# Self attention with its probabilities turned by VectorE and SBUF-to-SBUF transfers in place of TensorE transposes

## The chip, the cores and the metric

One of the eight cores of a Trainium2 chip runs the whole program. The metric is the device time of one execution in microseconds. TensorE multiplies, VectorE (DVE) and ScalarE (ACT) work on SBUF and PSUM, GpSimd (POOL) does small work and indirect transfers, SyncE (SP) issues the other transfers.

## The reference, cut to what matters

A decoder block for 4 batches of 1024 rows of 256 values, in float32: causal self attention (8 heads of 128), cross attention to 77 rows (16 heads of 16), a latent attention, and a layer of 4 experts. The change is in the first part:

```python
xn = x / jnp.maximum(l2, 1e-12) * scale_norm * gamma
qkv = jnp.einsum('bnc,fc->bnf', xn, w_qkv)
...
sim = jnp.einsum('bihd,bjhd->bhij', q, k)
sim = jnp.where(causal_mask, neg, sim)
attn = jax.nn.softmax(sim, axis=-1)
out = jnp.einsum('bhij,bjhd->bihd', attn, v)
out = out.reshape(b, n, DIM_INNER)
return jnp.einsum('bnf,cf->bnc', out, w_out)
```

## The kernel before

Every engine has its own instruction list, written out by hand in loops over batches `b`, heads `h` and tiles `t` of 128 query rows (`NT` = 8). Semaphores alone set the order between engines; within an engine the order is that of the list.

One head of self attention goes like this. TensorE projects Q and K (`project_q`, L949) and V (`project_v`, L959) from `turned_t` and the head's weights. For tile t it makes the scores against the t + 1 key blocks that the causal mask leaves (`scores`, L975); two tiles at a time have room in PSUM, so tile t + 2 waits for the exponential of tile t. VectorE takes the maximum of each row (`tile_max`, L1551 and L1555; from tile 4 on in two instructions), ScalarE the exponential with the row sums (`self_exps`, L762), VectorE multiplies with the reciprocal sum (`tile_inv`, `tile_norm`, L1561 and L1566). The products with V need the probabilities with keys on partitions. Twelve units do this: units 0 to 3 for query tiles 0 to 3 (key blocks 0 to 3), units 4 to 11 for query tiles 4 to 7 (key blocks 0 to 7). For each, TensorE transposes its blocks one by one against the identity (`turn_probs`, L990, 36 per head), ScalarE copies the result from PSUM (`take_probs`, L749), and TensorE multiplies it with V (`use_probs`, L1000). TensorE's list places the units of head h - 1 between the scores of head h (`products`), so `probs` has two buffers. VectorE copies the result of the products to `attn_t` (`take_out`, L1572).

After the last head the output projection runs over all eight heads (L934), and cross attention begins (L1094). SyncE loads each head's weights once V of the head two before is projected. The experts' stage at the end loads 128 rows at a time.

Of the kernel before, what the change touches and what calls it, by code (L numbers as in the profile page):

```python
# [22 lines left out]
ALU = mybir.AluOpType  # L23
# [3 lines left out]
P = 128  # L27
# [21 lines left out]

TURN_SELF, TURN_CROSS, TURN_CROSS_OUT, TURN_LATENT, TURN_NEXT, TURN_LATENT_OUT, TURN_GATE = range(7)  # L50
# [6 lines left out]
HALF = NT // 2  # L57

# [131 lines left out]
def decoder_block(nc, d):  # L190
    with ExitStack() as ctx:
# [53 lines left out]
        xp = sb("xp", [P, NT, D])  # L245
# [35 lines left out]
        ARENA = 29400  # L281
# [24 lines left out]
        v_rows = [r(NT, HD) for _ in range(2)]  # L306
        w_head = [r(KT, 3 * HD) for _ in range(2)]
        probs = [r(TRI[NT]) for _ in range(2)]
        probs_t = [r(BANK) for _ in range(4)]
# [27 lines left out]
        r = Region(self_end)  # L337
        over = Region(r.at)
        xk_blocks = over(KT, 2, CTX)
# [4 lines left out]
        assert over.at <= r.at + KT * T  # L344
        late_t = r(KT, T)

# [59 lines left out]
        probs_done = sem("probs_done")  # L406
        pt_done = sem("pt_done")
        pt_taken = sem("pt_taken")
# [72 lines left out]
        def _(sp):  # L481
# [19 lines left out]

            def batch_io(b):
                sp.dma_start(ctx_t[:], d["ctx"][b]).then_inc(ctx_in, 16)
                sp.dma_start(mask_u8[:], d["mask"][b].partition_broadcast(P).rearrange("p o n -> p (o n)")).then_inc(ctx_in, 16)
                sp.dma_start(mask_col[:], d["mask"][b].rearrange("o c -> c o")).then_inc(ctx_in, 16)
                for h in range(2, HEADS):

                    sp.wait_ge(v_done, b * (2 * HEADS) + 2 * (h - 1))
                    load_head(h, h % 2)
# [59 lines left out]
        def _(pool):  # L569
# [6 lines left out]
            nc.gpsimd.memset(xp[:, 0, :], 0.0).then_inc(consts_made, 1)  # L576
# [134 lines left out]
        def _(act):  # L711
# [13 lines left out]
            for b in range(0, BATCH):  # L725


                def take_qkv(h, par, qk=range(4), v=range(2)):

                    for i in qk:  # L730
                        act.wait_ge(qk_done, b * (4 * HEADS) + h * 4 + i + 1)
                        dst = (q_t if i < 2 else k_t)[par][:, (i % 2) * BANK:(i % 2 + 1) * BANK]
                        nc.scalar.activation(dst, ps[:, 4 + i % 3, :], ACT.Copy,  # L733
                                             scale=-float(HD) ** -0.5 if i < 2 else 1.0).then_inc(qk_taken, 1)
                    for i in v:
                        act.wait_ge(v_done, b * (2 * HEADS) + h * 2 + i + 1)
                        nc.scalar.activation(v_rows[par][:, 4 * i:4 * i + 4, :].rearrange("p t e -> p (t e)"),
                                             ps[:, 4 + (4 + i) % 3, :], ACT.Copy).then_inc(v_taken, 1)

                def take_probs(h, part):  # L740

                    for u in range((12 * part) // 8, (12 * (part + 1)) // 8):
                        g, kb = (0, u) if u < 4 else (1, u - 4)
                        lo = max(kb - 4 * g, 0) * P
                        act.wait_ge(pt_done, b * (HEADS * 12) + h * 12 + u + 1)
                        if u >= 4:

                            act.wait_ge(pv_done, b * (HEADS * 12) + h * 12 + u - 3)
                        nc.scalar.activation(probs_t[u % 4][:, lo:BANK], ps[:, 4 + u % 2, lo:BANK], ACT.Copy).then_inc(pt_taken, 1)  # L749

                def self_exps(h, par, before):
                    for t in range(NT):
                        if before is None and t == 2 and b > 0:
                            turn_copy(b - 1, TURN_GATE, late_t, None)
                        if before is None and t >= 2:
                            take_qkv(h + 1, 1 - par, [t - 2] if t < 6 else [], [t - 6] if t >= 6 else [])
                        if before is not None:
                            take_probs(before, t)
                        n = (t + 1) * P
                        buf = 2 * (t % 2)  # L760
                        act.wait_ge(max_done, b * (HEADS * NT) + h * NT + t + 1)
                        nc.scalar.activation(probs[par][:, TRI[t]:TRI[t] + n],  # L762
                                             ps[:, buf:buf + 2, :].rearrange("p a n -> p (a n)")[:, 0:n], ACT.Exp,
                                             bias=neg_max[:, par, t:t + 1], scale=-1.0,
                                             accum_out=row_sum[:, par, t:t + 1]).then_inc(exp_done, 1)

                take_qkv(0, 0)
                self_exps(0, 0, None)
                for i in range(0, HEADS // 2 - 1):
                    for u in range(2):  # L770
                        self_exps(i * 2 + u + 1, (u + 1) % 2, i * 2 + u)
                        take_qkv(i * 2 + u + 2, u % 2)
                self_exps(HEADS - 1, (HEADS - 1) % 2, HEADS - 2)
                for part in range(8):
                    take_probs(HEADS - 1, part)
# [85 lines left out]
        def _(pe):  # L861
# [53 lines left out]
            for b in range(0, BATCH):  # L915
# [25 lines left out]
                def project_q(h, par, which=range(4)):  # L941

                    for i in which:
                        if i == 3:

                            pe.wait_ge(qk_taken, b * (4 * HEADS) + h * 4 + 1)
                        w = (i // 2) * HD
                        for kt in range(KT):
                            last = nc.tensor.matmul(ps[:, 4 + i % 3, :], w_head[par][:, kt, w:w + HD],  # L949
# [4 lines left out]
                def project_v(h, par, which=range(2)):  # L954
                    for i in which:
                        pe.wait_ge(qk_taken, b * (4 * HEADS) + h * 4 + i + 2)
                        for t in range(4):
                            for kt in range(KT):
                                last = nc.tensor.matmul(ps[:, 4 + (4 + i) % 3, t * P:(t + 1) * P],  # L959
                                                        turned_t[:, kt, (4 * i + t) * P:(4 * i + t + 1) * P],  # L960
                                                        w_head[par][:, kt, 2 * HD:3 * HD],
# [3 lines left out]
                def scores(h, par, t):  # L965
# [4 lines left out]
                    if not isinstance(h, int) or h * NT + t >= 2:  # L970

                        pe.wait_ge(exp_done, b * (HEADS * NT) + h * NT + t - 1)
                    for c in range(0, n, BANK):
                        m = min(BANK, n - c)
                        last = nc.tensor.matmul(ps[:, buf + c // BANK, 0:m], q_t[par][:, t * P:(t + 1) * P],  # L975
                                                k_t[par][:, c:c + m], start=True, stop=True)
# [5 lines left out]
                def turn_probs(h, par, u):  # L982

                    g, kb = BLOCKS[u]
                    t0 = max(kb, 4 * g)
                    if u >= 2:
                        pe.wait_ge(pt_taken, b * (HEADS * 12) + h * 12 + u - 1)
                    pe.wait_ge(probs_done, b * (HEADS * NT) + h * NT + 4 * g + 4)
                    for t in range(t0, 4 * g + 4):
                        last = nc.tensor.transpose(ps[:, 4 + u % 2, (t - 4 * g) * P:(t - 4 * g + 1) * P],  # L990
                                                   probs[par][:, TRI[t] + kb * P:TRI[t] + (kb + 1) * P], ident[:])
                    last.then_inc(pt_done, 1)
# [1002 lines left out]
```

## Time and profile before

| | us |
|---|---|
| runs: median (lowest to highest) of 3 | 2564.5 (2548.9 to 2567.6) |
| span of the profiled execution | 2546.8 |
| TensorE busy in it | 2426.5 (95%) |
| VectorE busy | 1400.2 (55%) |
| ScalarE busy | 1063.1 (42%) |
| SyncE's transfers, share of 16 DMA engines | 5.1% |

The span runs from the first to the last instruction of one execution; the median is 17.7 us above it. Busy shares are means over stages with different limits. The chain of waits is followed back from the last instruction to whatever released each step; the busy time of a matmul overlaps with its neighbours', so times of matmuls are read from the chain.

### The profile page before, as it was taken

What the parts mean: (1) busy time and instruction counts of PE and PEld (TensorE: products, weight loads), DVE (VectorE), ACT (ScalarE), POOL (GpSimd) and SP (SyncE); (2) the same over time, 40 slices, a digit from 0 to 9 for tenths busy, and PEclk for the clock granted to TensorE, in tenths of its full rate; (3) what the DMA queues carried; (4) which work ended last, traced back from release to release, by engine and by line L of the source; (5) the groups of instructions that cost most, each with busy time, mean ns of one, the idle gap of its engine ahead of it and who ended that gap; (6) DMA issues with size and microseconds to landing.
All of it is one profiled execution on the core that took longest, in us unless ns stands there. A gap on an engine that the chain in (4) does not pass through costs nothing.

```text
span 2546.8 us, 43683 instructions
## 1 busy us (share of the span) xinstructions
PE 2426.5 (95%) x16484; PEld 1639.9 (64%) x16485; DVE 1400.2 (55%) x4188; ACT 1063.1 (42%) x2280; POOL 308.5 (12%) x418
## 2 busy tenths in 40 slices
PE   6999989999999999999999989999999999969997
PEld 4666665666666765666666665665667666559997
DVE  3444468855444467854443577844443678544443
ACT  3555234554555234554553325645453335612221
POOL 2000110111110110210100111211000111131111
PEclk9999999999999999999999999999999999979999
DMA  3000000000000000000000000000000000051111
GB/s 110 13 13 1 17 1 2 2 15 22 26 26 1 17 1 2 2 21 26 26 15 1 17 1 2 2 21 30 21 15 1 1 1 2 2 207 57 56 56 33
DMA packets 32161, 56.15 MB, mean 22 GB/s; under 512 B 7611, under 2 KB 23176, under 8 KB 31592
## 3 DMA queue, kind: packets, MB, share of 16 engines
q1 hardware_dynamic: 27224, 40.62, 5.1%
q0 software_dynamic: 4752, 13.02, 1.4%
q8 instruction: 123, 2.02, 0.3%
q14 instruction: 62, 0.51, 0.1%
HBM read 39.29 MB, written 14.32 MB: 21 GB/s over the span
## 4 chain that ended last, share of the span: by engine, by line
PE 90%; DVE 5%; ACT 3%; issue 1%; POOL 1%; DMA 0%; DVEq 0%; POOLq 0%; SPq 0%
PE ps L1295 12%; PE ps L1000 10%; PE ps L975 10%; PE ps L949 9%; PE ps L934 6%; PE ps L1325 6%; PE ps L1391 5%; PE ps L990 5%; PE ps L1405 5%; PE ps L959 4%; PE ps L1260 4%; PE ps L885 2%; PE ps L869 1%; PE ps L1126 1%; PE ps L1164 1%
## 5 line engine op out<-in xcount | busy, mean ns | idle before, releaser
L820 ACT ACTIVATE arena<-ps 128x512 f32<-128x512 f32 (+1 forms) x640 | 320.0, 552 | 272.9 <-PE ps L1295 270.1
L1295 PE MATMUL ps<-arena 32*128 32x256 f32 (+1 forms) x2560 | 387.0, 379 | 0.0
L1295 PEld LDWEIGHTS ps<-arena 32*128 32x128 f32 x2560 | 272.7, 184 | 111.8 <-issue 72.9
L1260 PE MATMUL ps<-arena 32*128 32x512 f32 (+3 forms) x1536 | 332.7, 523 | 3.9 <-ACT arena L810 3.9
L1000 PE MATMUL ps<-arena 128*128 128x512 f32 (+3 forms) x768 | 319.1, 502 | 7.6 <-ACT arena L749 3.4
L975 PE MATMUL ps<-arena 128*128 128x512 f32 (+3 forms) x768 | 290.0, 488 | 8.9 <-ACT arena L762 8.9
L749 ACT ACTIVATE arena<-ps 128x512 f32<-128x512 f32 (+3 forms) x384 | 187.7, 490 | 238.1 <-PE ps L990 234.5
L975 PEld LDWEIGHTS ps<-arena 128*128 128x128 f32 x768 | 140.4, 190 | 143.1 <-issue 124.5
L949 PE MATMUL ps<-turned_t,arena 128*128 128x512 f32 x512 | 229.2, 597 | 1.3 <-ACT turned_t L720 1.1
L1555 DVE CUSTOM_DVE_ANT_0 ps<-ps,causal_wide 128x128 f32<-128x128 f32 (+3 forms) x128 | 63.8, 500 | 301.5 <-PE ps L975 301.3
L762 ACT ACTIVATE arena<-ps,neg_max 128x128 f32<-128x128 f32 (+7 forms) x256 | 188.9, 738 | 79.3 <-DVE neg_max L1555 74.7
L990 PEld LDWEIGHTS ps<-ident,arena 128*128 128x128 f32 x1152 | 146.9, 143 | 97.8 <-issue 76.1
L1325 PE MATMUL ps<-arena,mv_rows 128*32 128x256 f32 (+1 forms) x2560 | 188.4, 369 | 2.7 <-POOL arena L653 2.7
L990 PE MATMUL ps<-ident,arena 128*128 128x128 f32 x1152 | 190.2, 275 | 0.0
L1754 DVE TENSOR_REDUCE arena<-ps 128x1 f32<-128x512 f32 x256 | 164.7, 685 | 43.1 <-PE ps L1260 41.1
L1551 DVE TENSOR_REDUCE low_part<-ps 128x1 f32<-128x512 f32 x128 | 88.5, 691 | 169.6 <-PE ps L975 169.6
L949 PEld LDWEIGHTS ps<-turned_t,arena 128*128 128x128 f32 x512 | 95.1, 192 | 106.6 <-issue 104.7
L1000 PEld LDWEIGHTS ps<-arena 128*128 128x128 f32 x768 | 117.2, 193 | 42.0 <-issue 25.2
L653 POOL TENSOR_SCALAR_AFFINE_SELECT arena<-arena 128x1024 f32<-128x1024 f32 x64 | 70.9, 1107 | 605.5 <-ACT arena L820 605.5
L733 ACT ACTIVATE arena<-ps 128x512 f32<-128x512 f32 x128 | 76.4, 597 | 155.7 <-PE ps L949 155.2
L1759 DVE CUSTOM_DVE_ANT_0 arena<-ps,causal_wide,arena 128x128 f32<-128x128 f32 (+3 forms) x256 | 127.4, 547 | 23.0 <-PE ps L1260 22.4
L1566 DVE TENSOR_SCALAR arena<-arena,inv_sum 128x128 f32<-128x128 f32 (+7 forms) x256 | 133.1, 520 | 10.5
(220 smaller groups left out, 3569.7 us busy)
## 6 DMA issues: line engine op xcount, KB each, us to landing
arena<-in_w_qkv SPq DMA_DIRECT2D x32, 384.0 KB, 3.1
arena<-in_w SPq DMA_DIRECT2D x2, 4096.0 KB, 17.8
xres_ids<-sorted_res SPq DMA_DIRECT2D x35, 129.0 KB, 2.3
xin<-sorted_rows SPq DMA_DIRECT2D x35, 128.0 KB, 2.0
xin<-in_x SPq DMA_DIRECT2D x4, 1024.0 KB, 5.7
w_out<-in_w_out SPq DMA_DIRECT2D x1, 1024.0 KB
out<-xin,out_row POOLq DMA_INDIRECT x35, 2.8
sorted_res<-xin SPq DMA_DIRECT2D x4, 129.0 KB, 2.4
```

The lines of the kernel that those rows point to most:

```text
L749: nc.scalar.activation(probs_t[u % 4][:, lo:BANK], ps[:, 4 + u % 2, lo:BANK], ACT.Copy).then_inc(pt_taken, 1)
L762: nc.scalar.activation(probs[par][:, TRI[t]:TRI[t] + n], ps[:, buf:buf + 2, :].rearrange("p a n -> p (a n)")[:, 0:n], ACT.Exp, bias=neg_ma ...
L820: nc.scalar.activation(mprobs_t[n % BUFS][:, j, 0:QUARTER + more], ps[:, item_bank(n, j), 0:QUARTER + more], ACT.Exp).then_inc(mexp_done, 1)
L934: last = nc.tensor.matmul(out, l[:, t * P:(t + 1) * P], w, start=(k == 0), stop=(k == len(lhs) - 1 and bias is None))
L949: last = nc.tensor.matmul(ps[:, 4 + i % 3, :], w_head[par][:, kt, w:w + HD], turned_t[:, kt, (i % 2) * BANK:(i % 2 + 1) * BANK], start=(kt ...
L975: last = nc.tensor.matmul(ps[:, buf + c // BANK, 0:m], q_t[par][:, t * P:(t + 1) * P], k_t[par][:, c:c + m], start=True, stop=True)
L990: last = nc.tensor.transpose(ps[:, 4 + u % 2, (t - 4 * g) * P:(t - 4 * g + 1) * P], probs[par][:, TRI[t] + kb * P:TRI[t] + (kb + 1) * P], ...
L1000: nc.tensor.matmul(ps[:, 6 + g, lo:BANK], v_rows[par][:, kb, :], probs_t[u % 4][:, lo:BANK], start=(kb == 0), stop=True, skip_group_check= ...
L1260: last = nc.tensor.matmul(ps[:, MAX_BANK[m], at:at + n], q_heads_t[rows_j, g, t * P:(t + 1) * P], k_heads_t[rows_j, g, c * BANK:c * BANK + ...
L1295: return nc.tensor.matmul(ps[:, item_bank(n, j), kb * QUARTER:kb * QUARTER + n_q], k_heads_t[rows_j, g, keys_at:keys_at + P], q_heads_t[ro ...
L1325: last = nc.tensor.matmul(ps[SLOT * j:SLOT * (j + 1), 7, QUARTER - n_q:QUARTER], mv_rows[:, 2 * p + kb, GROUP * g + j, :], mprobs_t[n % BU ...
L1754: last = nc.vector.tensor_reduce(part, scores, AX.X, ALU.max)
```

## The change

The transposes on TensorE and the copies behind them are gone. VectorE transposes the normalised probabilities in blocks of 32 x 32 within their own 32 partitions, from `probs` (now one buffer) to `turned_b` (`turn_blocks`). A block row must then go from 32 partitions to 32 others: SyncE issues for each head 16 transfers for the query tiles 0 to 3 (`low_moved`, 64 KB each) and 16 for the query tiles 4 to 7 (`high_moved`, 128 KB each), in runs of 512 bytes, from `turned_b` to `probs_t` (`move_blocks`). TensorE reads `probs_t` in runs of 32 columns.

`turned_b` has room for the keys 0 to 511 of the tiles 4 to 7 and for one more set: the low tiles, and after them the keys 512 to 1023 of the tiles 4 to 7. So the turns of the latter wait for the head's low transfers, and the low turns of the next head wait for this head's high transfers. TensorE's lists place V of head h + 1 and Q and K of head h + 2 at the end of head h. ScalarE now copies the products' result. In the last head the output projection of heads 0 to 6 comes before the products of head 7.

```diff
+UNITS_AT = ([0], [1], [2], [3], [4, 5], [6, 7], [8, 9], [10, 11])
+LAST_UNITS_AT = ([0], [1], [2], [3], [], [4], [5, 6], [7, 8, 9, 10, 11])
...
-        probs = [r(TRI[NT]) for _ in range(2)]
-        probs_t = [r(BANK) for _ in range(4)]
+        probs = r(TRI[NT])
+        probs_t = r(3 * HALF, 4, HALF, BLK)
...
+            def move_blocks(a, k, block, to, count):
+
+                src = turned_b.rearrange("p (b k) n -> p b k n", k=4)[a * BLK:(a + 1) * BLK, block:block + count, k, :]
+                dst = probs_t.rearrange("p b a t j -> p b a (t j)")[k * BLK:(k + 1) * BLK, to:to + count, a, :]
+                return sp.dma_start(dst, src)
...
+                for h in range(HEADS):
+                    if h + 2 < HEADS:
+
+                        sp.wait_ge(v_done, b * (2 * HEADS) + 2 * (h + 1))
+                        load_head(h + 2, h % 2)
+
+                    sp.wait_ge(blocks_turned, (b * HEADS + h) * TURNED + HALF)
+                    if h > 0:
+                        sp.wait_ge(pv_done, b * (HEADS * 12) + (h - 1) * 12 + HALF)
+                    for a in range(4):
+                        for k in range(4):
+                            move_blocks(a, k, HALF, 0, HALF).then_inc(low_moved, 16)
+
+                    sp.wait_ge(blocks_turned, (b * HEADS + h) * TURNED + TURNED)
+                    if h > 0:
+                        sp.wait_ge(pv_done, b * (HEADS * 12) + h * 12)
+                    for a in range(4):
+                        for k in range(4):
+                            move_blocks(a, k, 0, HALF, NT).then_inc(high_moved, 16)
...
+                def use_probs(h, units):
+
+                    for u in units:
+                        g, kb = BLOCKS[u]
+                        t0 = max(kb - 4 * g, 0)
+                        if u == 0:
+                            pe.wait_ge(v_taken, b * (2 * HEADS) + h * 2 + 2)
+                            pe.wait_ge(low_moved, (b * HEADS + h + 1) * MOVES)
+                        if u == 4:
+                            pe.wait_ge(high_moved, (b * HEADS + h + 1) * MOVES)
...
+                for h in range(1, HEADS):
+                    for t in range(NT):
+                        scores(h, t)
+                        use_probs(h - 1, UNITS_AT[t] if h < HEADS - 1 else LAST_UNITS_AT[t])
+                    if h + 1 < HEADS:
+                        project_v(h + 1)
+                    if h + 2 < HEADS:
+                        project_qk(h + 2)
...
+                def turn_blocks(h, t, first, end, at):
+
+                    dve.wait_ge(normed, b * (HEADS * NT) + h * NT + t + 1)
+                    nc.vector.transpose(turned_b[:, at:at + end - first, (t % 4) * BLK:(t % 4 + 1) * BLK],
+                                        probs[:, TRI[t] + first * BLK:TRI[t] + end * BLK].rearrange("p (b j) -> p b j", j=BLK)
+                                        ).then_inc(blocks_turned, 1)
...
+                        if t == 4:
+                            turn_low(h, 0)
+                            turn_low(h, 1)
+                        if t == 5:
+                            turn_low(h, 2)
+                            turn_low(h, 3)
+                    for t in range(HALF, NT - 1):
+                        turn_blocks(h, t, 0, 16, 0)
+                    tile_norm(h, NT - 1)
+                    turn_blocks(h, NT - 1, 0, 16, 0)
+                    for t in range(HALF, NT):
+                        turn_high(h, t)
```

TensorE, tiles 4 and 5 of head 1, before: L975 are scores, L990 transposes of one unit, L1000 its product.

```order
L975 MATMUL ps<-arena 128x512
L975 MATMUL ps<-arena 128x128
L990 MATMUL ps<-ident,arena 128x128 x4
L1000 MATMUL ps<-arena 128x512
L975 MATMUL ps<-arena 128x512
L975 MATMUL ps<-arena 128x256
L990 MATMUL ps<-ident,arena 128x128 x4
L1000 MATMUL ps<-arena 128x512
```

The same place in the changed kernel, where L1017 are scores and L1036 products:

```order
L1017 MATMUL ps<-arena 128x512 [waits exp_done]
L1017 MATMUL ps<-arena 128x128
L1036 MATMUL ps<-arena 128x512 [waits high_moved]
L1036 MATMUL ps<-arena 128x512
L1017 MATMUL ps<-arena 128x512 [waits exp_done]
L1017 MATMUL ps<-arena 128x256
```

Units 4 and 5 stand there together behind one wait for the high transfers, with the scores of tile 5 behind them.

VectorE, from tile 7's maximum to the last turns of the head, in the changed kernel (L1579 and L1583 are the maximum, L1592 the normalisation, L1598 the turns):

```order
L1579 TENSOR_REDUCE low_part<-ps 128x1
L1583 ISA ps,neg_max<-ps,causal_wide,low_part 128x512
L1583 ISA neg_max 128x1
L1590 RECIPROCAL inv_sum<-row_sum 128x1
L1592 TENSOR_SCALAR arena<-arena,inv_sum 128x896
L1598 STREAM_TRANSPOSE arena<-arena 128x16x32 x3
L1590 RECIPROCAL inv_sum<-row_sum 128x1
L1592 TENSOR_SCALAR arena<-arena,inv_sum 128x1024
L1598 STREAM_TRANSPOSE arena<-arena 128x16x32
L1598 STREAM_TRANSPOSE arena<-arena 128x4x32
L1598 STREAM_TRANSPOSE arena<-arena 128x8x32
L1598 STREAM_TRANSPOSE arena<-arena 128x12x32
```

One more turn of 16 blocks follows. Before, the reciprocal and the normalisation of tile 7 ended the head, with a copy of the products' result behind them.

SyncE, one head in the changed kernel, where a row stood for the head's weights (L493) alone:

```order
L493 DMA arena<-in_w_qkv 128x768
L516 DMA arena<-arena 32x4x128 x16
L516 DMA arena<-arena 32x8x128 x16
```

The weights of the head two later come first, and 32 transfers have been put behind them.

## Rows read from the trace of the kernel before

**Rows 1.** The page: busy time, and the chain's shares by engine.
```profile
PE 2426.5 (95%) x16484; PEld 1639.9 (64%) x16485; DVE 1400.2 (55%) x4188; ACT 1063.1 (42%) x2280; POOL 308.5 (12%) x418
...
PE 90%; DVE 5%; ACT 3%; issue 1%; POOL 1%; DMA 0%; DVEq 0%; POOLq 0%; SPq 0%
```

**Rows 2.** Chain in order of time: start us, us, what.
```profile
by line: PE ps L1295 11.9%; PE ps L1000 10.5%; PE ps L975 9.8%; PE ps L949 8.7%; PE ps L934 6.5%; PE ps L1325 6.4%; PE ps L1391 5.0%; PE ps L990 4.8%; PE ps L1405 4.8%; PE ps L959 4.5%; PE ps L1260 4.1%; PE ps L885 1.6%; PE ps L869 1.4%; PE
...
22.25 8.65 PE ps L949 x16
...
277.24 24.44 PE ps L934 x112
...
306.01 3.43 PE ps L1094 x8
...
633.39 6.87 PE ps L949 x16
...
640.26 3.57 PE ps L959 x32
...
664.10 6.87 PE ps L949 x16
```

**Rows 3.** Timeline of VectorE in one head: start us, us, instruction.
```profile
634.42 0.16 DVE L1561 RECIPROCAL inv_sum<-row_sum 128x1 f32<-128x1 f32 x1 [0.53 <-ACT arena L762]
...
634.62 0.75 DVE L1566 TENSOR_SCALAR arena<-arena,inv_sum 128x1024 f32<-128x1024 f32 x1
...
655.30 0.69 DVE L1551 TENSOR_REDUCE low_part<-ps 128x1 f32<-128x512 f32 x1 [0.90 <-PE ps L975]
...
656.63 0.55 DVE L1566 TENSOR_SCALAR arena<-arena,inv_sum 128x640 f32<-128x640 f32 x1
...
659.40 0.69 DVE L1551 TENSOR_REDUCE low_part<-ps 128x1 f32<-128x512 f32 x1 [1.61 <-PE ps L975]
...
660.87 0.62 DVE L1566 TENSOR_SCALAR arena<-arena,inv_sum 128x768 f32<-128x768 f32 x1
...
662.30 0.69 DVE L1551 TENSOR_REDUCE low_part<-ps 128x1 f32<-128x512 f32 x1 [0.82 <-PE ps L975]
...
663.91 0.69 DVE L1566 TENSOR_SCALAR arena<-arena,inv_sum 128x896 f32<-128x896 f32 x1
```

**Rows 4.** By line: least, median and greatest ns of one.
```profile
L1555 DVE CUSTOM_DVE_ANT_0 ps<-ps,causal_wide x128: 292/516/700, 34.9 to 1915.5; 128x128 f32<-128x128 f32 x32, 128x256 f32<-128x256 f32 x32, 128x384 f32<-128x384 f32 x32, 128x512 f32<-128x512 f32 x32
...
L1566 DVE TENSOR_SCALAR arena<-arena,inv_sum x256: 285/520/754, 35.9 to 1931.5; 128x128 f32<-128x128 f32 x32, 128x384 f32<-128x384 f32 x32, 128x640 f32<-128x640 f32 x32, 128x896 f32<-128x896 f32 x32
```

**Rows 5.** Timeline of SyncE's queue near the program's start.
```profile
5.34 0.43 SPq L495 DMA_DIRECT2D bq<-in_bq  x1
5.81 0.43 SPq L495 DMA_DIRECT2D bk<-in_bk  x1
```

**Rows 6.** The page's DMA issues: KB each, us to landing.
```profile
xin<-sorted_rows SPq DMA_DIRECT2D x35, 128.0 KB, 2.0
```

**Rows 7.** DMA over 2290 to 2540 us: the queue's packets, MB, share; issues.
```profile
q1 hardware_dynamic: 8928, 8.16, 12.1%
...
xres_ids<-sorted_res SPq DMA_DIRECT2D x31, 129.0 KB, 2.3
xin<-sorted_rows SPq DMA_DIRECT2D x31, 128.0 KB, 2.0
```

**Rows 8.** Windows: busy us by engine, granted clock, DMA share, GB/s.
```profile
3.00:4.50 1.50, 0.00 (x0) 0.00 (x0) 0.00 (x0) 0.00 (x0) 1.44 (x2) 1.00 1.01 346
```

**Rows 9.** Timeline of TensorE: two waits, the brackets give their us.
```profile
369.84 2.02 PE L1176 MATMUL ps<-mw_qd,turned_t 128*128 128x128 f32 x16 [1.34 <-ACT turned_t L720]
...
612.10 0.93 PE L975 MATMUL ps<-arena 128*128 128x256 f32 x2 [2.21 <-ACT arena L762]
```

**Rows 10.** Windows behind these two waits (columns as in Rows 8).
```profile
369.80:373.80 4.00, 3.96 (x26) 3.75 (x27) 2.53 (x13) 0.00 (x0) 3.45 (x8) 1.00 0.02 4
...
612.00:616.00 4.00, 3.90 (x10) 2.45 (x11) 2.02 (x8) 1.56 (x6) 0.00 (x0) 0.57 0.00 0
```

More of the change, by code:

```diff
@@ L343, in decoder_block @@
         drop = over(CTX)
-        assert over.at <= r.at + KT * T
+        assert over.at <= w_head_at + KT * 3 * HD
+        r = Region(self_end)
+        turned_b = Region(r.at)(T // BLK, P)
         late_t = r(KT, T)
+        xp = r(NT, D)
+        xk_blocks = r(KT, 2, CTX)
         best = r(NT)
@@ L725, in _, with take_qk @@
             for b in range(0, BATCH):
-                def take_qkv(h, par, qk=range(4), v=range(2)):
-                    for i in qk:
+                def take_qk(h, which=range(4)):
+                    for i in which:
                         act.wait_ge(qk_done, b * (4 * HEADS) + h * 4 + i + 1)
-                        dst = (q_t if i < 2 else k_t)[par][:, (i % 2) * BANK:(i % 2 + 1) * BANK]
-                        nc.scalar.activation(dst, ps[:, 4 + i % 3, :], ACT.Copy,
+                        dst = (q_t if i < 2 else k_t)[h % 2][:, (i % 2) * BANK:(i % 2 + 1) * BANK]
+                        nc.scalar.activation(dst, ps[:, 4 + i % 2, :], ACT.Copy,
@@ L734, in take_qkv, with take_v @@
                                              scale=-float(HD) ** -0.5 if i < 2 else 1.0).then_inc(qk_taken, 1)
[L735 removed]
+                def take_v(h, which=range(2)):
+                    for i in which:
                         act.wait_ge(v_done, b * (2 * HEADS) + h * 2 + i + 1)
[L737 to L738 removed]
@@ L740, in take_probs @@
[L740 to L749, printed above, removed]
@@ L767, in _ @@
[L767 to L775, printed above, removed]
+                        nc.scalar.activation(v_rows[h % 2][:, 4 * i:4 * i + 4, :].rearrange("p t e -> p (t e)"),
+                                             ps[:, 4 + i, :], ACT.Copy).then_inc(v_taken, 1)
@@ L778, in _ @@
+                for g in range(2):
+                    take_out(HEADS - 1, g)
                 act.wait_ge(consts_in, CONSTS)
@@ L1582, in head @@
-                        if before is None and b > 0 and t == 2:
+                            tile_norm(h, t - 1)
+                        if h == 0 and b > 0 and t == 2:
                             route_logits(b - 1, 7, route)
-                        if before is None and b > 0 and t == 4:
+                        if h == 0 and b > 0 and t == 4:
                             route_places(b - 1, route)
-                        if before is not None and t == 5:
-                            take_out(before, 0)
@@ L1593, in _ @@
+                    tile_norm(h, NT - 1)
+                    turn_blocks(h, NT - 1, 0, 16, 0)
+                    for t in range(HALF, NT):
+                        turn_high(h, t)
                 route = Count((b - 1) * ROUTE_STEPS)
-                head(0, 0, None)
-                for i in range(0, HEADS // 2 - 1):
-                    for u in range(2):
-                        head(i * 2 + u + 1, (u + 1) % 2, i * 2 + u)
+                for h in range(HEADS - 1):
+                    head(h)
```

267 lines of the change are left out of this document (127 added, 140 removed).

## Prediction

> **What bounds the kernel now.** I read the busy line first, then the chain, then one stretch of it. TensorE is busy for 95% of the span and the chain of waits runs through it for 90% [rows 1]: whatever leaves TensorE is won, until something else is late. The chain in order of time then gives the size of the stage [rows 2]: the first query projection of batch 0 starts at 22.25 us and the first cross-attention query at 306.01, so self attention lasts 283.8 us of that batch. Inside it the same projection comes back every 30.7 us (664.10 less 633.39). One head is 16 records of 512 columns in 6.87 us for Q and K, 3.57 us for V, then scores and products with V over 4608 columns each. At 0.859 us per 512 columns (two records of 0.43) these are 7.73 us each. Transposes have 4.8% of the chain, 122 us, 3.8 us in each of 32 heads [rows 2]. That is 29.7 us; the missing 1.0 us are small waits.
>
> **What leaves.** The 36 transposes per head: 3.8 us of TensorE's own time. The rest of a head, 25.9 us, stays. ScalarE loses twelve copies and gains two; VectorE loses those two. ScalarE is at 42% and nothing of it was on the path, so I count nothing there. With one buffer for the probabilities instead of two, an exponential must wait until the last head's tile has been turned; VectorE runs in order and does these turns ahead of the next head's maxima, so this wait ends no later than the one for the maximum.
>
> **What comes: VectorE.** Twelve block transposes, 4608 columns. No row shows one. The ends are the normalisation, 0.52 ns per column from its 285 to 754 ns over 896 columns, and twice the 1.06 ns of the maximum (292 to 700 ns over 384) [rows 4]. I take the middle price, one column in 1.04 ns and 0.16 us per instruction, since a turn is one pass like the maximum. That is 6.7 us a head; VectorE, at 55%, has room for it on average, but not in the places where it stands.
>
> **What comes: the path.** In head h, units 0 to 3 of the products wait for the low transfers, units 4 to 11 for the high ones. SyncE issues 16 of each, one head's low, then its high. VectorE can only turn the next head's low tiles when the high transfers have landed, and its turns of high columns wait for the low transfers. This makes a loop which must close once per head. From one landing of the high transfers:
>
> (a) TensorE was waiting with unit 4. It does units 4 and 5 (1.72 us) and the scores of tile 5 (768 columns, 1.29): 3.0 us. Behind the wait stand the scores of tiles 5 to 7, so VectorE stands too.
>
> (b) TensorE goes on with units 6 to 9 and the scores of tiles 6 and 7, 6.4 us. VectorE's maximum of tile 5 with the normalisation of tile 4 (655.30 to 657.18, 1.9 us), two low turns (1.25) and the same for tile 6 (2.1) hide in that [rows 3].
>
> (c) VectorE alone: tile 7 (662.30 to 664.60, 2.3 us), three turns of 512 columns (2.1), reciprocal and normalisation of tile 7 (634.42 to 635.37, 0.95) [rows 3], its turn (0.7), four turns of the high columns (1.97): 8.0 us. With 0.2 us for handing over, (a) to (c) are 17.6 us. The projections, 10.4 us of TensorE, run beside (c) and the transfers.
>
> (d) H, the high transfers: 16 of 128 KB. SyncE issues one in 0.475 us (5.34 to 5.81) [rows 5], so 7.6 us for 16. A lone load of 128 KB lands after 2.0 us [rows 6]; 0.4 of them are its packets, 1.6 remain for the last one here. The data: 4096 packets of 512 bytes, 256 for each of 16 queues and one more per transfer that signals (62 loads of 128 rows in one stretch leave 62 x 144 = 8928 packets [rows 7]), so 272 in a row. No row has such packets. Lower end: in a full stream 346 GB/s move at a DMA share of 1.01, 47 ns per 1 KB and queue [rows 8]; half of it for half the bytes is 6.4 us, less than the issuing, and H is 7.6 + 1.6 = 9.2. Upper end: 54 ns whatever the size (12.1% of 16 x 250 us over 8928) [rows 7], 14.7 us, H 16.3. Neither row is nearer to 512 bytes among 32 partitions; I take the middle, 12.8.
>
> The Trainium skill speaks against this change at that place: "SBUF — State Buffer", section "Door 1: The DMA port swizzle", says that a transfer reaches as many of 16 ports as its partitions lead to, and that 32 partitions in a row lead to 8. Each transfer here has 32. From that page's 436 GB/s, an estimate is 218 GB/s, 9.6 us for the data and 11.2 for H; the sum below would then come to 2552. No run here shows a transfer of 32 partitions.
>
> (e) The clock. Unit 4 then finds TensorE idle: the loop less TensorE's own 25.9 us is a wait of over 4 us. Before, one wait of 2.21 us in a batch is followed by a granted clock of 0.57 over 4 us, which is 3.4 us at 1.2 GHz, a loss of 1.7 us; after a wait of 1.34 us the clock stays at 1.00 [rows 9, 10]. So each head loses 1.7 us, and in (a), on the loop.
>
> The loop is 17.6 + 12.8 + 1.7 = 32.1 us, against 30.7. Its ends are 27.0 (17.6 + 9.2 = 26.8, or TensorE's 25.9 with its 1.0 us of small waits; the wait at unit 4 is then near 1 us and the clock holds) and 35.6.
>
> **The low transfers** cost nothing: 7.6 + 1.6 = 9.2 us after the low turns, and VectorE reaches the turns that need them 9.4 us after (the rest of (b) and (c)). This cover is thin: beyond 54 ns a packet they are late as well. The head's weights stand in SyncE's queue behind the high transfers, but are wanted only at the end of the next head. GpSimd's longer fill happens once, while it waits for the input.
>
> **The sum for batch 0.** Start to the first landing: TensorE's 6.87 + 3.57 + 6.87 + 7.73, 0.8 for the first copies, 8.0 of VectorE, 0.2, H 12.8: 46.8. Six loops: 192.6. The last head: units and scores left 8.8, context keys and values 1.4 (820 columns), clock 1.7, 24.44 us of output projection for seven heads (the same 112 records as before [rows 2]), units 0 to 3 of head 7, 2.15: 38.5. This hides head 7's transfers, 38 being more than a loop. End: units 4 to 11, eight tiles, a copy, half a turn: 10.7. Together 288.6, and 0.5 us of small waits for each of seven heads, half of those that TensorE has now: 292.1. That is 8.3 us more than 283.8, 33 us over four batches, 2580 us against the profiled span of 2546.8. The median of the runs, 2564.5, is 17.7 above that span; with this, **2597 us**, 1.3% slower: the 122 us are given back in waits.
>
> **Rivals.**
> Transfers are cheap (other side): packets below 28 ns leave the issuing as the limit, H is 9.2 and the loop 27.0. 43.2 + 162 + 38.5 + 10.7 + 3.5 = 257.9 a batch, 104 us less in all: **2461**. For it: the stream at 346 GB/s, and DMA queues idle over this stage. Against it: 32 partitions.
> The clock holds, or the wait stays below 2.2 us: 1.7 us less seven times a batch, **2549**. Against it: the one wait of that length in the trace.
> Transfers are dearer than any row: 54 ns, and twice that because queues meet at the same partitions. The high ones take 31.1, the low ones 17.2 and decide too: 6.2 + 17.2 + 2.0 + 31.1 + 1.7 = 58.2 a loop, 183 us a batch, some **3330**. It begins at 54 ns.
> Blocks of four bytes turn at half speed: 3328 columns of (c), 3.5 us a loop, **2695**.
>
> **How the numbers follow.** Forecast 0.48, cheap transfers 0.22, clock 0.12, dear transfers 0.10, slow turns 0.08. The upper end of H, 35.6 us a loop, also gives 2695. A range of 2450 to 2700 leaves out only the dear transfers and a bit. About 1% is what a measurement here can tell from no change. Faster by over 1%: cheap transfers and 0.05 of the forecast's low side, 0.27. Within 1%: the clock's case and 0.13 of the forecast, 0.25. Slower: 0.48.
>
> **What would show it.** In the changed kernel's trace: the query projections 32 us apart; TensorE waiting at unit 4 for the high transfers in each head, 4 to 6 us, with a granted clock near 0.5 after it; turns of 512 columns in 0.69 us; 16 issues in 7.6 us and 12.8 us from the first of them to the last landing; no wait of VectorE for low transfers. The forecast is wrong if unit 4 does not wait, if the turns or the products with their pieces of 32 columns (taken at the old price; at half speed they would cost 7.7 us a head) are slow, or if SyncE's issues are longer for these shapes.

## The result and the profile after

The changed kernel takes 2726.2 us (median of 4 runs, 2723.4 to 2728.2), the kernel before 2564.1 in the same session: a ratio of 1.064, 95% interval 1.060 to 1.067, slower by 6.4%. The forecast was slower by 1.3%, with 2700 as the upper end: the sign was right, the size was not. The profiled execution spans 2726.1 us, 179.3 more than before.

The page of the changed kernel: TensorE is busy for 47 us less, but its share of the chain fell from 90 to 57% [rows 1]. SyncE's queue holds 20%, DMA 6%.
```profile
PE 2379.9 (87%) x15332; PEld 1573.8 (58%) x15333; DVE 1538.5 (56%) x4508; ACT 920.1 (34%) x1960; POOL 309.3 (11%) x418
...
PE 57%; SPq 20%; DVE 10%; DMA 6%; issue 3%; ACT 2%; POOL 2%; DVEq 0%; POOLq 0%; ACTq 0%
```
Its chain in order of time, batch 0 (start us, us, what), for [rows 2]: from the first query projection to the first cross-attention query (L1118) now 319.5 us in place of 283.8. The loops begin at 75.24 and end at 291.24 (L1036 are the products with V): six in 216.0 us, 36.0 each.
```profile
22.92 9.45 PE ps L990 x16
...
75.24 1.22 PE ps L1036
...
291.24 2.08 PE ps L1036 x2
...
305.00 24.17 PE ps L1095 x112
...
342.46 2.84 PE ps L1118 x6
```
One loop in batch 1, the same view, from unit 4 to the next unit 4, 37.4 us (it is one of the longer ones, see below):
```profile
674.66 3.78 PE ps L1036 x4
678.44 1.92 PE ps L1017 x4
...
682.27 1.09 DVE arena L1598 x2
683.37 0.58 SPq L516
684.00 0.60 SPq L516
...
693.66 2.04 DMA arena<-arena
695.72 1.70 DVE arena L1598 x4
697.44 0.59 SPq L516
...
708.71 3.27 DMA arena<-arena
...
712.02 3.78 PE ps L1036 x4
```
Read it from the top. Units 4 and 5 and the scores of tile 5 (L1017) take 5.7 us; the granted clock, as a share of the full one, is 0.50 from 674.66 to 678.40 us. VectorE handles tile 5 and turns the last low blocks. Then SyncE issues the low transfers, 10.3 us to the start of the last one and 2.0 from there to its landing, and nothing else is late: TensorE's units 6 to 9 and VectorE's tiles 6 and 7, which were to hide them, are not on the chain. Then come VectorE's high turns, 1.7 us, and the high transfers, 11.3 and 3.3. Of 37.4 us SyncE's two rows of issues and their landings are 26.9.

What was late shows in the timelines of VectorE (turns; the bracket is the idle time before) and of TensorE (unit 4), and in TensorE's waits for transfers at the products (us in total, times, longest), 7.7 us on average:
```profile
691.78 0.71 DVE L1598 STREAM_TRANSPOSE arena<-arena 128x512 f32<-128x512 f32 x1
695.72 1.69 DVE L1598 STREAM_TRANSPOSE arena<-arena 128x128 f32<-128x128 f32 x4 [3.23 <-DMA arena<-arena]
```
```profile
674.66 3.78 PE L1036 MATMUL ps<-arena 128*128 128x512 f32 x4 [10.12 <-DMA arena<-arena]
...
PE ps L1036 <- DMA arena<-arena: 215.1, 28, 10.1
```
The turns cost what was forecast (0.71 us for 512 columns against 0.69), but the four high ones wait 3.2 us for the low transfers. SyncE's issues by line, one set of 16 low and one of 16 high (ns least/median/greatest, first and last start): a median of 0.60 and 0.62 us with 0.04 between two, where [rows 5] have 0.43.
```profile
L516 SPq DMA_DIRECT2D arena<-arena x16: 585/602/1222, 683.4 to 693.7; - x16
...
L516 SPq DMA_DIRECT2D arena<-arena x16: 586/619/1163, 697.4 to 708.7; - x16
```

### The profile page after: what moved, and what is told of

Read it like the earlier page. It is cut to its first block, busy times and chain, and to the rows that moved or that the text cites. A ratio compares the mean times of both kernels' runs of the same rounds, so it can differ in the third digit from the quotient of the medians.

```text
span 2726.1 us, 42082 instructions
## 1 busy us (share of the span) xinstructions
PE 2379.9 (87%) x15332; PEld 1573.8 (58%) x15333; DVE 1538.5 (56%) x4508; ACT 920.1 (34%) x1960; POOL 309.3 (11%) x418
## 4 chain that ended last, share of the span: by engine, by line
PE 57%; SPq 20%; DVE 10%; DMA 6%; issue 3%; ACT 2%; POOL 2%; DVEq 0%; POOLq 0%; ACTq 0%
SPq L516 20%; PE ps L1319 11%; PE ps L1349 6%; PE ps L1036 5%; DMA arena<-arena 5%; PE ps L1415 5%; PE ps L1429 4%; PE ps L1095 4%; PE ps L1284 4%; PE ps L1017 3%; DVE arena L1598 3%; PE ps L972 2%; PE ps L907 1%; PE ps L923 1%; PE ps L1150 1%
## 5 line engine op out<-in xcount | busy, mean ns | idle before, releaser
L1036 PE MATMUL ps<-arena 128*128 128x512 f32 (+3 forms) x768 | 341.4, 564 | 231.1 <-DMA arena<-arena 215.1
L1036 PEld LDWEIGHTS ps<-arena 128*128 128x128 f32 x768 | 157.7, 214 | 353.8 <-DMA arena<-arena 221.3
L1598 DVE STREAM_TRANSPOSE arena<-arena 128x512 f32<-128x512 f32 (+3 forms) x384 | 195.0, 552 | 265.0 <-DMA arena<-arena 263.9
L1017 PE MATMUL ps<-arena 128*128 128x512 f32 (+3 forms) x768 | 321.9, 532 | 4.1 <-ACT arena L764 3.0
L1017 PEld LDWEIGHTS ps<-arena 128*128 128x128 f32 x768 | 157.1, 211 | 176.7 <-issue 153.4
L990 PE MATMUL ps<-turned_t,arena 128*128 128x512 f32 x512 | 230.1, 599 | 1.1 <-ACT turned_t L751 1.1
L1579 DVE TENSOR_REDUCE low_part<-ps 128x1 f32<-128x512 f32 x128 | 88.1, 688 | 184.5 <-PE ps L1017 184.4
L990 PEld LDWEIGHTS ps<-turned_t,arena 128*128 128x128 f32 x512 | 96.5, 193 | 109.0 <-issue 105.0
L1592 DVE TENSOR_SCALAR arena<-arena,inv_sum 128x128 f32<-128x128 f32 (+7 forms) x256 | 133.2, 520 | 10.6
L1800 DVE CUSTOM_DVE_ANT_0 arena<-ps,causal_wide 128x128 f32<-128x128 f32 (+3 forms) x256 | 113.1, 488 | 43.8 <-PE ps L1284 43.3
L1001 PE MATMUL ps<-arena,turned_t 128*128 128x128 f32 x1024 | 129.4, 287 | 6.3 <-ACT arena L751 6.3
L1415 PEld LDWEIGHTS ps<-turned_t,arena 128*128 128x128 f32 x1120 | 132.9, 195 | 3.3 <-ACT turned_t L882 1.6
L1415 PE MATMUL ps<-turned_t,arena 128*128 128x128 f32 x1120 | 133.4, 278 | 0.9 <-ACT turned_t L882 0.9
```

Source lines behind the costliest of these rows:

```text
L990: last = nc.tensor.matmul(ps[:, 4 + i % 2, :], w_head[h % 2][:, kt, w:w + HD], turned_t[:, kt, (i % 2) * BANK:(i % 2 + 1) * BANK], start=( ...
L1017: last = nc.tensor.matmul(ps[:, buf + c // BANK, 0:m], q_t[h % 2][:, t * P:(t + 1) * P], k_t[h % 2][:, c:c + m], start=True, stop=True)
L1036: nc.tensor.matmul(ps[:, 6 + g, t0 * P:BANK].rearrange("p (t a j) -> p t a j", a=4, j=BLK), v_rows[h % 2][:, kb, :], probs_t[:, u, :, t0:H ...
L1415: last = nc.tensor.matmul(ps[:, 1 + 2 * par + n, k * P:(k + 1) * P], w1_now[par][:, kt, (4 * n + k) * P:(4 * n + k + 1) * P], xs_t[par][:, ...
L1598: nc.vector.transpose(turned_b[:, at:at + end - first, (t % 4) * BLK:(t % 4 + 1) * BLK], probs[:, TRI[t] + first * BLK:TRI[t] + end * BLK] ...
L1800: last = nc.vector.tensor_tensor_reduce(max_junk[s % 2][:, at:at + n], scores, causal_wide[:, BANK - n:BANK], 1.0, part if c == 1 else MAS ...
```

## The experiments

Theory 1 after this reading: SyncE issues 32 transfers a head at 0.645 us one after the other, and both sets lie on the loop. Theory 2, the rival: pieces of 512 bytes between strips of 32 partitions move slowly, and who issues them does not matter. Each run's expectation gives its own two theories in full. The code fences are cut to the lines of each edit that matter, against the kernel that it builds on. TensorE waits at unit 4 28 times in the changed kernel, 7 in each batch, and what a loop gains is counted over these 28.

**The transfers alone.** 

> Leaves out the whole computation: SyncE only issues transfers between two SBUF tiles, one set after the other, each set waiting until the one before has landed. Sets of 16: the low ones as in the changed kernel (32 partitions, 4 pieces of 512 bytes), the high ones (8 pieces of 512 bytes), the high ones in pieces of 1 KB, rows of 2 KB and of 4 KB of 32 partitions, rows of 512 bytes and 1 KB of 128 partitions, one piece of 512 bytes of 32 partitions, the high ones again, and at last the high ones from two queues, SyncE and ScalarE 8 each. Theory 1, issuing is the limit: a low and a high set are both issued in 10.3 us (0.645 us each) and the high ones land within 3.3 us of the last issue, the set of single pieces takes 10 us too, and from two queues the high set falls from 13.6 to some 8.5 us. Theory 2, the packets of 512 bytes are the limit (in the changed kernel 2 MB of high ones moved at some 185 GB/s, 11.3 us): the high set from two queues takes 11 us or more as before, longer rows are faster at the same number of issues, and the issues of small sets are shorter than 0.645 us.

The windows of eight sets, each window starting well behind the set's first issue (us, GpSimd busy, granted clock, DMA share, GB/s). In order: low, high, 1 KB pieces, 2 KB rows, 512 bytes and 1 KB of 128 partitions, single pieces, high from two queues.
```profile
22.50:30.50 8.00, 0.00 (x0) 1.00 0.43 102
34.50:42.50 8.00, 0.00 (x0) 1.00 0.88 199
46.80:54.80 8.00, 0.00 (x0) 1.00 0.89 203
59.00:67.00 8.00, 0.00 (x0) 1.00 0.41 100
82.60:90.60 8.00, 0.00 (x0) 1.00 0.34 100
94.20:102.20 8.00, 0.00 (x0) 1.00 0.60 200
105.80:113.80 8.00, 0.00 (x0) 1.00 0.10 25
130.00:138.00 8.00, 0.00 (x0) 1.00 1.20 221
```
And the issues by line of the low, the high and the single pieces:
```profile
L266 SPq DMA_DIRECT2D dst<-src x16: 592/602/742, 20.6 to 30.4; - x16
...
L266 SPq DMA_DIRECT2D dst<-src x16: 585/617/626, 32.4 to 42.3; - x16
...
L266 SPq DMA_DIRECT2D dst<-src x16: 555/591/592, 103.8 to 113.2; - x16
```
An issue takes 0.59 to 0.62 us whether it moves 16 KB or 128, in pieces of 512 bytes or rows of 4 KB, over 32 partitions or 128. The low set is a matter of issuing (DMA share 0.43). One transfer of 128 KB every 0.645 us is 203 GB/s, so the 199 to 203 GB/s of the sets with 128 KB are the price of issuing too. But the high set is close to a second limit, with a DMA share of 0.88: two queues move 221 GB/s, no more. Theory 1 holds for the low set; for the high set both limits lie at nearly the same place, and there theory 2 is right that a second queue brings little.

**A second queue.** 

> ScalarE issues 8 of the 16 high transfers of each head after it has taken the projections of Q and K, SyncE the other 8; what is moved, the low transfers and the order of all else stay. There are 28 loops in the whole kernel. Theory 1, issuing is the limit: the high ones need 14.5 us in the changed kernel (11.2 of issuing, 3.3 to the landing); 8 issues in 5.2 us, 3.3 to the landing and about 1 us because ScalarE starts later give 9.5, so 5 us less in each loop, 140 us in all: 2586 us. Theory 2, the packets of 512 bytes are the limit: 2 MB at 185 GB/s are 11.3 us and the last landing 1.6, so 1.6 us less in each loop: 2680 us.


```
+                def move_high(h):        # ScalarE, behind take_qk(h + 2)
+                    act.wait_ge(blocks_turned, (b * HEADS + h) * TURNED + TURNED)
+                    for i in range(8, 16):
+                        move_blocks(act, i // 4, i % 4, 0, HALF, NT).then_inc(high_moved, 16)
```
2658.5 us, ratio 1.037 (1.034 to 1.040), nearer to theory 2. But a third thing stands in the chain of this kernel: ScalarE's queue has 7% of it. The next head's exponentials stand behind its 8 issues (ScalarE issues for 213.9 us ahead of them, in 28 places), and TensorE waits for them (waits of TensorE, total us, times, longest):
```profile
PE ps L1024 <- ACT arena L785: 164.1, 29, 6.9
```

**A buffer for the low blocks.** 

> The low blocks get a buffer of their own (half of a tile of the latent attention, whose zeros and ones GpSimd writes again in each batch), so VectorE's high turns wait no longer for the low transfers, nor its low turns for the high ones. Theory 1, the low transfers (12.3 us from the first issue) are on the loop: VectorE's wait of 2.6 to 3.2 us at the first high turn goes, units 6 to 9 with the scores of tiles 6 and 7 take its place in part, and a loop falls from 36.5 to some 34.2 us: 28 times 2.3 is 64, 2660 us. Theory 2, the buffers don't matter since SyncE's queue is in order and the high issues start only behind the low ones: 2715 to 2726 us, with SyncE without a pause between low and high issues.


```
+        turned_low = mv_rows.rearrange("p t h n -> p (t h n)")[:, 0:T // BLK // 2 * P].rearrange("p (b n) -> p b n", n=P)
...
                     if t == 0 and b + h > 0:
-                        dve.wait_ge(high_moved, (b * HEADS + h) * MOVES)
+                        dve.wait_ge(low_moved, (b * HEADS + h) * MOVES)
...
-                    if t == HALF:
-                        dve.wait_ge(low_moved, (b * HEADS + h + 1) * MOVES)
```
2648.2 us, ratio 1.033 (1.030 to 1.036): 78 us less than the changed kernel, 2.8 a loop, theory 1. Through the shared buffer the low transfers were on the loop.

**A quarter of the transfers.** 

> Moves only the first strip of 32 partitions, 4 transfers in place of 16 for the low and for the high blocks; the products with V read this strip four times, in the same shapes, so three quarters of the probabilities are left out of the result. Theory 1 and 2 alike, SyncE's transfers bound the loop: the low ones are hidden, the high ones take 2.6 us of issuing and about 3 to the landing, 19.9 + 5.6 = 25.5 us is less than TensorE's own 25.9 with about 1 us of small waits, and 28 loops lose 9.5 us each: 2450 to 2470 us. A rival, that VectorE's turns, the clock or the products with pieces of 32 columns hold the loop by themselves: 2560 us or more.


```
-                    for a in range(4):
+                    for a in range(1):
...
-                                         probs_t[:, u, :, t0:HALF, :].rearrange("p a t j -> p t a j"),
+                                         probs_t[:, u, 0:1, t0:HALF, :].to_broadcast([P, 4, HALF - t0, BLK]).rearrange("p a t j -> p t a j"),
```
2429.7 us, ratio 0.948 (0.945 to 0.951), 20 us below the expected range. With turns, pieces and order as they are, cheap transfers make the kernel 5.2% faster than before; unit 4 comes back after 26.1 us, near TensorE's own 25.9. So nothing but the transfers, and the clock that falls while TensorE waits for them, holds the loop above that. Units 4 and 5 take 1.88 us here, against 1.72 at the old price and twice that at half speed, so the products are not slowed by their pieces of 32 columns.
```profile
670.36 1.88 PE L1036 MATMUL ps<-arena 128*128 128x512 f32 x4
...
696.48 1.88 PE L1036 MATMUL ps<-arena 128*128 128x512 f32 x4
```

**The clock.** 

> The changed kernel with 8 matmuls of 512 columns (0.86 us each at the full clock, 6.9 us) into a free bank ahead of the wait at unit 4, in six of the seven loops of each batch; their result is not used. Theory 1, the clock that falls in the wait of 7 to 10 us costs as much as the units behind it show (3.78 us for units 4 and 5 in place of 1.72): the filler leaves a wait of 1 to 3 us, the clock holds, and 24 loops lose 2.06 us each, 49 in all: 2677 us. Theory 2, the rest of the wait is enough to let the clock fall, or the filler is late for the transfers as often as it helps: 2715 us or more.


```
                         if u == 4:
+                            if 0 < h < HEADS - 1:
+                                pe.wait_ge(out_taken, b * (2 * HEADS) + (h - 1) * 2 + g + 1)
+                                keep_warm(8, 7)
                             pe.wait_ge(high_moved, (b * HEADS + h + 1) * MOVES)
```
2673.4 us, ratio 1.044 (1.041 to 1.047): 53 us less, 2.2 for each of the 24 loops with the filler, theory 1. TensorE in this kernel, a loop without the filler (head 0) and one with it: the wait falls from 9.98 to 1.23 us, units 4 and 5 from 3.78 to 1.98.
```profile
661.63 3.78 PE L1039 MATMUL ps<-arena 128*128 128x512 f32 x4 [9.98 <-DMA arena<-arena]
...
698.14 1.98 PE L1039 MATMUL ps<-arena 128*128 128x512 f32 x4 [1.23 <-DMA arena<-arena]
```

**Both edits.** 

> The low blocks in a buffer of their own and ScalarE as the second queue for 8 of 16 high transfers, both edits in one kernel. With the first edit alone a loop takes some 34 us and the high ones 14.6 of them. Theory 1, issuing of SyncE is what is left: 8 issues in 5.2 us and 3.3 to the landing, 6 us less in each of 28 loops, 2480 us. Theory 2, a strip of 32 partitions limits the data (the high set took 11.0 us from two queues with nothing else running, 12.3 from one): 2 to 3 us less in each, 2565 to 2590 us.

2644.9 us, ratio 1.033 (1.030 to 1.036): nothing beyond the buffer alone, and both theories missed. TensorE's waits for transfers at the products are gone (0.2 us, once); it waits 141.9 us in 28 places for exponentials behind ScalarE's issues. The wait that was removed came back behind another engine.

**Another order of transfers, earlier turns.** 

> As the kernel with both edits, and three more: transfers in an order in which each reads another strip of 32 partitions and writes another one than the transfer ahead of it; ScalarE issues 6 in place of 8; VectorE turns all low blocks behind the maximum of tile 4 and the first 512 columns of tiles 4 to 6 ahead of or behind the last maxima in place of behind tile 7. Theory 1, transfers of the same strips were in each other's way: the high ones take 10 issues of 0.645 and 2 us to the landing, 8.5, with 3.0 + 6.4 + 7.1 a loop of 25.0, so that TensorE's own 25.9 us with 1 us of small waits is the limit: 2440 to 2460 us. Theory 2, 32 partitions are slow in any order: the high ones take 11, the clock still falls in the wait, a loop is 29.5 us: 2530 us.

> Leaves out the whole computation. Sets of 16 transfers of 128 KB, each set behind the landing of the one before: loads from HBM into 128 partitions (rows of 1 KB), stores from SBUF to HBM of the same shape, loads from HBM into 32 partitions with pieces of 512 bytes, the high transfers strip by strip and in the diagonal order from SyncE; then from ScalarE alone, from both queues strip by strip, from both in the diagonal order 8 and 8, and 10 and 6. Theory 1, an issue takes longer when its source is SBUF: loads from HBM take 0.475 us each, stores and moves 0.645; theory 2, it is 0.645 in any row of 16, and the 0.475 of the kernel before was the start of a row. From both queues strip by strip 11 us as before; diagonal 7 to 8 us if the strips were in each other's way, 11 if 32 partitions are slow in any order.


```
-                    for i in range(8):
-                        move_blocks(sp, i // 4, i % 4, 0, HALF, NT).then_inc(high_moved, 16)
+                    for i in range(10):
+                        move_blocks(sp, i % 4, (i + i // 4) % 4, 0, HALF, NT).then_inc(high_moved, 16)
```
The kernel takes 2616.5 us, ratio 1.023 (1.019 to 1.027), slower than both theories had it, again with ScalarE's queue at 6% of the chain. The transfers alone say what the order is worth: a set takes 12.5 us to the start of the next from SyncE alone, 11.9 from both queues strip by strip, and 12.0 from both in the diagonal order, 8 and 8. The order is worth nothing. From the same run, issues by line: loads from HBM, stores to HBM, loads from HBM into 32 partitions in pieces.
```profile
L282 SPq DMA_DIRECT2D src<-in_x x16: 362/432/433, 20.6 to 27.6; - x16
...
L282 SPq DMA_DIRECT2D sorted_rows<-src x16: 326/449/456, 30.6 to 37.9; - x16
...
L282 SPq DMA_DIRECT2D dst<-in_x x16: 599/608/721, 39.7 to 49.6; - x16
```
The 0.43 us of [rows 5] is real, but it belongs to whole rows of 128 partitions with one side in HBM; theory 1 had the stores at 0.645 and was wrong there. Between SBUF tiles, or in pieces over 32 partitions, it is 0.6.

**Earlier turns with one queue.** 

> The low blocks in a buffer of their own, all transfers of SyncE strip by strip as in the changed kernel, and VectorE's turns earlier: all low blocks behind the maximum of tile 4, the first 512 columns of tile 4 behind that of tile 6, of tiles 5 and 6 behind that of tile 7. With the own buffer alone VectorE's high turns end 18 to 19 us after the start of unit 4 and the high ones land 13.8 us later. Theory 1, SyncE's 16 issues and their last landing close the loop: 1.1 us less of turns ahead of them and low issues that end earlier, 28 loops shorter by 1.5 to 2.5 us: 2580 to 2605 us against 2648. Theory 2, the transfers are so close behind one another (low, then high, 3 MB in each loop) that what starts earlier ends no earlier: 2640 us.


```
                         if t == 4:
-                            turn_low(h, 0)
-                            turn_low(h, 1)
-                        if t == 5:
-                            turn_low(h, 2)
-                            turn_low(h, 3)
-                    for t in range(HALF, NT - 1):
-                        turn_first(h, t)
+                            for low in range(HALF):
+                                turn_low(h, low)
+                        if t == 6:
+                            turn_first(h, 4)
+                        if t == 7:
+                            turn_first(h, 5)
+                            turn_first(h, 6)
```
2617.4 us, ratio 1.024 (1.019 to 1.028), between the two: 31 us, 1.1 a loop, just the turns that were to leave the path. ScalarE's six issues and the diagonal order, which the kernel at 2616.5 had besides, bought nothing on balance.

**Unit 4 later.** 

> As the kernel with earlier turns, and unit 4 and those behind it stand one tile later on TensorE, behind the scores of tile 5: [0], [1], [2], [3], none, [4, 5], [6, 7], [8 to 11]. Theory 1, the loop from one landing of the high transfers to the next is what costs: it loses 1.3 us of scores of tile 5 and the 1.5 us of two units, from 30 to some 27 us (1.7 + 1.5 + 3.2 + 7.0 + 13.3), close to TensorE's own 25.9 with 1 us of small waits, and with shorter waits the clock holds: 2450 to 2510 us. Theory 2, TensorE then waits for VectorE's maxima as long as it waited for the transfers, since no units stand between the scores of tiles 4 and 5: 2560 us or more.

> As the kernel with earlier turns, and unit 4 and those behind it two tiles later, behind the scores of tile 6: [0], [1], [2], [3], none, none, [4, 5], [6 to 11]. Theory 1: the loop of the transfers is some 24 us, shorter than TensorE's own 25.9, so it waits no longer at unit 4 but about 1 us for the maxima of tiles 5 and 6: 2440 to 2480 us. Theory 2, the waits for VectorE at the scores of tiles 6 and 7 take the place of the one at unit 4: 2520 us or more.


```
-UNITS_AT = ([0], [1], [2], [3], [4, 5], [6, 7], [8, 9], [10, 11])
+UNITS_AT = ([0], [1], [2], [3], [], [], [4, 5], [6, 7, 8, 9, 10, 11])
```
One tile later 2508.2 us, ratio 0.981 (0.976 to 0.985); two tiles later **2480.5 us, ratio 0.969 (0.965 to 0.974)**: faster by 3.1% than the kernel before and by 9.0% than the changed one, and theory 1 both times, at the slow end of its range. The last line below gives TensorE's waits for transfers in the kernel with the units two tiles later: 8 places are left of 28. A loop of this kernel in TensorE's timeline takes 27.4 us from unit 4 to unit 4 (725.08 less 697.65), which waits no longer here; there are waits of under 0.5 us at the scores of tiles 5 and 6 (L1026).
```profile
697.65 1.88 PE L1045 MATMUL ps<-arena 128*128 128x512 f32 x4
...
721.50 1.56 PE L1026 MATMUL ps<-arena 128*128 128x512 f32 x4 [0.18 <-ACT arena L794]
723.48 1.77 PE L1026 MATMUL ps<-arena 128*128 128x512 f32 x4 [0.41 <-ACT arena L794]
725.08 1.88 PE L1045 MATMUL ps<-arena 128*128 128x512 f32 x4
...
PE ps L1045 <- DMA arena<-arena: 27.8, 8, 6.7
```

**The place of unit 4 alone.** 

> The changed kernel with one edit alone, the place of the products on TensorE: [0], [1], [2], [3], none, none, [4, 5], [6 to 11]; the shared buffer, the turns and SyncE's queue stay. Theory 1, without a buffer of their own the low transfers keep VectorE in the loop: from one landing of the high ones to the next low turns and tile 5 (3.6 us), low transfers 12.3, high turns 1.7, high transfers 14.3, 32 us in place of 36.5, 28 times 4.5 is 126: 2600 us, slower than the kernel before. Theory 2, the place of unit 4 alone was the fault: 2500 us or less, as with all three edits.

2603.3 us, ratio 1.014 (1.013 to 1.016), theory 1. The one line is worth 123 us, buffer and turns 109, all three 246: the gains about add up (232), and only together do they leave most heads without a wait at unit 4.

## Why the prediction was wrong, by its own steps

**What held.** TensorE's transposes left and nothing else of it; the loop closes once per head from one landing of the high transfers to the next; unit 4 waits in every head but the last of a batch (7.7 us on average, forecast 4 to 6); the clock falls behind it; a turn of 512 columns costs 0.7 us. The price of a turn was written as 1.04 ns a column where [rows 4] give 1.06, which is 0.1 us a head. The rival of cheap transfers, 2461, is near what the kernel with a quarter of them shows, 2430.

**The step that failed** is "The low transfers cost nothing", with the price under it, 0.475 us an issue. At 0.645 the low ones take 12.3 us and not 9.2. The cover was put at 9.4 and was 9.1 (683.37 to 692.49), so VectorE stands for the 3.2 us shown, where the prediction had no wait. In the loop shown, the terms are:

- (a) with (e): 5.7 us (3.78 + 1.92) against 4.7. The scores of tile 5 ran slowly too.
- (b) and (c): 17.1 us against 14.6 with the 0.2 for handing over; VectorE's tile 5 and low turns 3.0, the low transfers 12.3, the high turns 1.7. The low transfers hide TensorE's units 6 to 9 and VectorE's tiles 6 and 7, and not the other way round.
- (d): 14.5 us (697.44 to 711.98) against 12.8. Issuing was taken at 7.6 and took 11.3; the middle between 9.2 and 16.3 made up for part of it. This loop is one of twelve with two indirect transfers of GpSimd (L710 and L711) beside the high ones, and in these (d) is 14.1 to 14.8; in the sixteen heads without them, all of batch 0's among them, it is 13.5 to 13.8.

That is 37.3 against 32.1; over the six loops of batch 0, 36.0. Batch 0 came to 319.5 against 292.1: the start to the first landing 52.3 against 46.8 (both sets in a row there too), loops 23.4 more, the last head and the end 51.2 against 49.2 and the 3.5 us of small waits.

Four times the 35.7 us that batch 0 lost is 143, and the span lost 179.3. Nearly all of the other 36 lie in batches 1 to 3, which the prediction took as equal to batch 0. From one batch's first cross-attention query to the next one's the kernel before takes 556.2, 556.5 and 556.2 us, the changed one 601.8, 604.2 and 604.3, so each of these batches loses 46 to 48:
```profile
342.46 3.70 PE ps L1118 x8
...
944.27 3.70 PE ps L1118 x8
...
1548.50 3.70 PE ps L1118 x8
...
2152.78 3.70 PE ps L1118 x8
```
Most of the difference to batch 0 is in the first head. From the first query projection to the first low transfer batch 1 takes 35.1 us (611.12 to 646.21) and batch 0 25.0 (22.92 to 47.88). Work of the batch before stands there on the chain, between head 0's tiles and so ahead of its transfers:
```profile
617.04 1.67 DVE rows L1838 x4
618.71 2.68 DVE xres_ids L1844 x8
...
627.61 3.88 PE ps L937 x32
```
The kernel before has this work as well, but its first head is only 3.6 us longer in batch 1 than in batch 0 (58.5 against 54.9 from its first projection of queries and keys to the one that follows). No run took this work out of head 0, so that it costs the difference is read from the chain alone.

**Why the range missed.** Its upper end let H grow to 16.3 but kept the low set at 9.2, though both have the same price: one unknown stood in two places and was varied in one. The text named the doubt ("if SyncE's issues are longer for these shapes") and gave it no rows and no chance. The sign was in part luck: it hung on the middle for H, which no row supported; with H at the 9.2 of its own issue price the sum was 2461, faster than before.

**The rule of the Trainium skill** ("SBUF — State Buffer", "Door 1: The DMA port swizzle"), that 32 partitions in a row lead to 8 of 16 ports, was turned into an estimate of 218 GB/s. The transfers alone agree with the estimate: at 200 GB/s strips of 32 partitions keep the DMA at a share of 0.88, 128 partitions at 0.60, and two queues of strips end at 221 GB/s.

With H at 11.2 by that estimate the sum was 2552, so the text's "speaks against this change" did not fit its own number. With one queue issuing came first: 16 issues of 0.645 us are 10.3 us, the data at 221 GB/s 9.5, and H took 13.5 us and more in the kernel.

**The clock's loss** was put at 1.7 us a head; the filler gave back 2.2 a loop.

## What to carry to other kernels

Price a transfer's issue by rows of the same kind of transfer, both ends and the pieces, and let the same unknown price move every place where it stands. When a result makes a round over three engines within each iteration, write the loop down: what lies on it counts in full, and moving a consumer later on an in-order engine (one line, 123 us) can be worth more than a second queue. A queue on another engine is not free: its issues stand in front of that engine's own work.

## What the runs showed of the hardware that was not expected

An issue between SBUF tiles took a median of 0.59 to 0.62 us for 16 KB as for 128 KB. With two queues on strips at once and nothing else running, the medians were 0.74 to 1.14 us and the longest 1.09 to 1.64 on each engine; in the kernel with ScalarE as the second queue its exponentials stood behind these issues.

The prediction took a wait of 2.21 us as enough for the clock to fall [rows 9, 10]. In the kernel with only the units moved, windows of units 4 and 5 behind waits of 3.02 and of 2.83 us have granted clocks of 0.56 and 1.00:
```profile
712.89:716.30 3.41, 3.41 (x5) 1.53 (x6) 3.33 (x10) 0.99 (x2) 1.17 (x1) 0.56 0.08 31
744.72:746.70 1.98, 1.98 (x4) 0.68 (x4) 1.90 (x7) 0.17 (x1) 0.00 (x0) 1.00 0.20 79
```
The length of the one wait is not what decides alone; what does was not tried.
